# Router logits of the last pair but one as summed products on VectorE between the first expert tiles, in place of transposes and products on TensorE

### What is the reference?

```python
x = x + gnn(layernorm(x), adj, W, b)          # x: 3327 x 256, adj: 3327 x 3327, heads side by side
x2 = layernorm(x)
logits = x2 @ Wg + bg                         # 8 experts
scores = softmax(logits); e = argmax(scores)  # one expert per row, weighted by its score
h = relu(x2 @ W1[e] + b1[e]) @ W2[e] + b2[e]  # 256 -> 1024 -> 256
return x + h * score
```

### What does the change do?

The logits of pair 11 are now computed with `router(11, ...)` on VectorE: six of its sixteen summed products come behind the norm of pair 12 and ahead of the relus of tile 1, the other ten and the addition of the bias between those relus and `normalize_rows` of tile 2. The four transposes, the copy out of PSUM and the four products of pair 11 are gone, along with one of two buffers. Pair 12 keeps its way on TensorE: its transposes follow `hidden` of tile 1 and its products stand between the two halves of `output` of tile 0, as before.

```diff
             copy_fxT(1)
-            keep_turned(0)
             for i in range(EARLY_SLOTS):
                 relu_hT(i + 1, (i + 1) % FFN_RING)
                 if i == 0:
-                    keep_turned(1)
+                    keep_turned()
                 copy_fxT(i + 2)
...
             transpose_fx(1)
-            turn_last(0)
             for i in range(EARLY_SLOTS):
                 hidden(i + 1, (i + 1) // FFN_RING, (i + 1) % FFN_RING)
                 if i == 0:
-                    router_last(0)
-                    turn_last(1)
+                    turn_last()
                     pe.wait_ge(s_free, CHUNKS)
                 output(i, i % FFN_RING, at, 0, 4)
                 transpose_fx(i + 2)
                 if i == 0:
-                    router_last(1)
+                    router_last()
                 output(i, i % FFN_RING, at, 4, HB)
...
             finish_shifts(CHUNKS - 1)
+            router(CHUNKS - 2, 0, 6)
             for i in range(EARLY_SLOTS):
                 if i == 1:
-                    keep_last_logits(1)
+                    keep_last_logits()
                     choose(late, EARLY_K, TILES)
                 relu_hT(i + 1, (i + 1) % FFN_RING)
                 if i == 0:
-                    keep_last_logits(0)
+                    router(CHUNKS - 2, 6, DOTS)
                 normalize_rows(i + 2, (i + 2) // FFN_RING, (i + 2) % FFN_RING)
                 finish_rows(i, i // FFN_RING, i % FFN_RING)
```

More of the change, by code:

```diff
@@ L277, in build @@
         yb = cut2.take(D)
-        turned = [cut2.take(CT * D) for _ in range(2)]
-        turned = [t.rearrange("p (c k t) -> p c k t", c=CT, k=DK) for t in turned]
+        turned = cut2.take(CT * D).rearrange("p (c k t) -> p c k t", c=CT, k=DK)
         late = routing_buffers(Cut(scratch, SCRATCH), cut2, TILES, LATE_SLOTS)
@@ L288, in build @@
         p_gate = p_S[0:E, 0:D].rearrange("e (k p) -> e k p", k=DK)
-        p_log = [p_S[:, at:at + CT * E].rearrange("p (c e) -> p c e", e=E) for at in (64, 64 + CT * E)]
+        p_log = p_S[:, 64:64 + CT * E].rearrange("p (c e) -> p c e", e=E)
         p_hT = p_agg[1][:, :, :].rearrange("p c (j t) -> p (c j) t", t=P)
@@ L689, in slot_masks, with keep_turned @@
                                      scale=-1.0).then_inc(s_slotmask, 1)
-            def keep_turned(n):
-                act.wait_ge(s_T2, n + 1)
-                nc.scalar.activation(turned[n], p_T[0][:, :, :, :], ACT.Copy).then_inc(s_T2s, 1)
+            def keep_turned():
+                act.wait_ge(s_T2, 1)
+                nc.scalar.activation(turned, p_T[0][:, :, :, :], ACT.Copy).then_inc(s_T2s, 1)
             check(0, 0)
@@ L858, in project, with turn_last @@
                 last.then_inc(s_proj, 1)
-            def turn_last(n):
-                c = CHUNKS - 2 + n
+            def turn_last():
+                c = CHUNKS - 1
                 pe.wait_ge(s_xn2, c + 1)
[L863 to L866, removed]
+                pe.wait_ge(s_table, 1)
                 for j in range(CT):
@@ L870, in turn_last, with router_last @@
                 last.then_inc(s_T2, 1)
[L872 to L877, removed]
+            def router_last():
+                pe.wait_ge(s_T2s, 1)
+                pe.wait_ge(s_lowtop, len(GROUPS))
                 for j in range(CT):
                     for k in range(DK):
-                        last = nc.tensor.matmul(p_log[n][:, j, :], turned[n][:, j, k, :], wg_sb[:, k, :],
+                        last = nc.tensor.matmul(p_log[:, j, :], turned[:, j, k, :], wg_sb[:, k, :],
                                                 start=k == 0, stop=k == DK - 1)
@@ L1149, in router, with keep_last_logits @@
                     nc.vector.tensor_tensor(mine, mine, bg_sb[:, :, :], ALU.add).then_inc(s_logs, 1)
[L1151 to L1154, removed]
+            def keep_last_logits():
+                dve.wait_ge(s_log, 1)
+                c = CHUNKS - 1
+                nc.vector.tensor_tensor(logits[:, c * CT:(c + 1) * CT, :], p_log, bg_sb[:, :, :], ALU.add).then_inc(s_logs, 1)
             row_stats(0)
```

### What did one profiled run look like?

The page is one execution under the profiler, slowest core; times in us unless marked ns, Lnnn a source line. Parts: engine busy times, 40 slices in busy tenths (PEclk is TensorE's granted clock), DMA queues, the critical chain, the costliest instruction groups (busy, mean ns, idle before and its releaser), DMA issues.

```text
span 467.4 us, 8767 instructions
## 1 busy us (share of the span) xinstructions
PE 431.2 (92%) x2555; PEld 314.6 (67%) x2556; DVE 232.6 (50%) x929; ACT 184.8 (40%) x373; POOL 129.2 (28%) x238
## 2 busy tenths in 40 slices
PE   7999994998999998899987999999999999999990
PEld 5333442444444353689976987988989898898980
DVE  4789593944828668494555332333232333323230
ACT  4577948447266667033113921212222121212210
POOL 3547230201002010421332232424233342424330
PEclk9899997999999999999998999999999999999996
DMA  8999797277675758989444536464554646464500
GB/s 320 403 415 400 293 364 323 58 293 304 255 287 179 298 245 233 416 303 389 161 108 138 209 118 192 143 207 129 186 153 168 181 148 213 129 202 138 184 14 7
DMA packets 24525, 104.08 MB, mean 223 GB/s; under 512 B 6272, under 2 KB 8374, under 8 KB 18856
## 3 DMA queue, kind: packets, MB, share of 16 engines
q1 hardware_dynamic: 20232, 93.10, 55.0%
q0 software_dynamic: 4256, 10.49, 6.9%
HBM read 97.63 MB, written 7.53 MB: 225 GB/s over the span
## 4 chain that ended last, share of the span: by engine, by line
PE 74%; DMA 8%; DVE 8%; issue 6%; ACT 1%; POOL 1%; POOLq 0%; DVEq 0%; SPq 0%; ACTq 0%
PE p_agg L815 30%; PE p_y L1012 18%; PE p_agg L999 17%; DMA x_sb<-x_rows,row_in 7%; PE p_y L856 3%; PE p_T L902 3%; PE p_T L856 2%; DMA arena<-adj 1%; DVE x_sb L1421 1%; DVE reuse L1412 1%; DVE reuse L1432 1%; ACT arena L655 1%; DVE reuse L1427 1%; DVE reuse L1088 1%; PE p_S L880 0%
## 5 line engine op out<-in xcount | busy, mean ns | idle before, releaser
L815 PE MATMUL p_agg<-arena 128*128 128x512 bf16 (+1 forms) x728 | 158.9, 374 | 7.0 <-issue 3.9
L815 PEld LDWEIGHTS p_agg<-arena 128*128 128x128 f16 x728 | 68.1, 96 | 88.7 <-issue 12.8
L999 PEld LDWEIGHTS p_agg<-x_sb,arena 128*128 128x128 f32 x1024 | 119.4, 192 | 1.9 <-ACT x_sb L769 0.3
L1012 PE MATMUL p_y<-arena,reuse 128*128 x496 | 119.2, 384 | 0.7 <-DVE reuse L1412 0.7
L999 PE MATMUL p_agg<-x_sb,arena 128*128 128x128 f32 x1024 | 119.6, 275 | 0.0
L655 ACT ACTIVATE arena<-arena 128x1536 bf16<-128x1536 uint16 (+3 forms) x52 | 82.5, 1586 | 47.3 <-DMA arena<-adj 46.4
L1012 PEld LDWEIGHTS p_y<-arena,reuse 128*128 128x128 f32 x496 | 90.6, 193 | 10.7 <-issue 0.8
L548 POOL DMA_INDIRECT x_sb<-x_rows,row_in x33 | 35.0, 1059 | 146.1 <-DVE reuse L1432 144.1
L1412 DVE TENSOR_SCALAR reuse<-p_agg,b_now 128x128 f32<-128x128 f32 x128 | 36.0, 345 | 72.5 <-PE p_agg L999 72.5
L762 ACT ACTIVATE reuse<-p_agg,b_now 128x128 f32<-128x128 f32 x128 | 36.4, 367 | 90.1 <-PE p_agg L999 90.1
L1427 DVE TENSOR_TENSOR reuse<-p_y,x_sb 128x256 f32<-128x256 f32 x31 | 13.2, 425 | 73.7 <-PE p_y L1012 73.7
(11 more groups left out here) (155 smaller groups left out, 298.8 us busy)
## 6 DMA issues: line engine op xcount, KB each, us to landing
arena<-w_exp SPq DMA_DIRECT2D x33, 1024.0 KB, 5.2
arena<-adj SPq DMA_DIRECT2D x10, 1792.0 KB, 7.5
arena<-adj SPq DMA_DIRECT2D x10, 1536.0 KB, 11.2
arena<-w_exp SPq DMA_DIRECT2D x2, 3072.0 KB, 13.4
arena<-adj SPq DMA_DIRECT2D x6, 768.0 KB, 15.0
x_rows<-rows POOLq DMA_DIRECT2D x13, 258.0 KB, 3.2
arena<-adj SPq DMA_DIRECT2D x2, 1664.0 KB, 8.4
x_sb<-x SPq DMA_DIRECT2D x3, 768.0 KB, 16.6
```

The costliest lines, as they stand in the source:

```text
L815: last = nc.tensor.matmul(p_agg[b % 2][:, f, 0:WIDTHS[b]], parts[:, k, part, f * P:(f + 1) * P], adj_half[u][:, :, k - k0, :, 1], start=k ...
L999: last = nc.tensor.matmul(p_hT[:, j, :], w1_ring[slot][:, f * HID + j * P:f * HID + (j + 1) * P], fxT[:, f, :], start=f == 0, stop=f == DK ...
L1012: last = nc.tensor.matmul(p_y[:, 0:D], hT_sb[slot][:, j, :], arena[:, bass.ds(at + j * D, D)], start=j == 0, stop=j == HB - 1)
```

### How long did it take before?

| | |
|---|---|
| runs, median (lowest to highest) | 472.67 us (471.61 to 472.95) |
| the profiled execution: its own time, its span | 469.15 us, 467.4 us |
| PE busy over the span | 431.2 us (92%) |
| DVE busy | 232.6 us (50%) |
| ACT, POOL busy | 184.8 us (40%), 129.2 us (28%) |
| mean granted TensorE clock | 0.977 |
| chain that ended last | PE 74%, DMA 8%, DVE 8%, issue 6% |

### What happened to the run time?

Run time went up by 1.4%.

| | before | after the change |
|---|---|---|
| median (lowest to highest), 6 runs each | 471.95 us (468.79 to 472.95) | 477.62 us (475.62 to 480.66) |
| ratio, with its 95% interval | | 1.0139 (1.0086 to 1.0192) |
| profiled execution: own time, span | 469.15 us, 467.4 us | 480.21 us, 478.4 us |
| mean granted TensorE clock | 0.977 | 0.964 |
| DVE busy | 232.6 us | 237.6 us |

The change costs some 6 us: 5.7 by the medians, 6.6 by the ratio. The two profiled executions lie 11 us apart, more than the medians: one is among the fastest of its kernel, the other near the slowest. So the stretch of the change is compared by times measured from the start of `hidden` of tile 1 (213.49 us before, 216.16 us after); `hidden` of tile 0, ahead of which nothing was changed, is later by the same 2.67 us.

The account below looks back on a forecast made before the run. TensorE, running almost without a gap in program order, was taken to bound the stretch, with VectorE's rows of tile 2 now late. 3.2 + 1.6 = 4.8 us on 472.67 gave 477.5; likeliest 477.3 us, range 475.0 to 479.3.

Parts of the forecast that it names:

- The two terms of the sum: Around tile 2's transposes: 3.2 us for late normalized rows plus 1.6 us for a lower TensorE clock, 4.8 us together.
- VectorE hands over the rows late, by 3.2 us: Between the halves of tile 0's output: TensorE waits some 4 us for tile 2's normalized rows, transposing them 3.2 us later.
- the 0.8 us taken from TensorE goes into the wait: Removing pair 11's products readies TensorE about 0.8 us sooner, but it then only waits longer for tile 2's rows.
- the removed transposes give nothing: Pair 11's transposes on TensorE only filled a wait for ScalarE's copy, so removing them gains nothing.
- the clock falls behind the wait, for 1.6 us: Behind TensorE's new wait for tile 2's rows, a lower granted clock costs 1.6 us, as behind an earlier 3.39 us wait.
- nothing if the clock holds: Behind the new wait, the 1.6 us clock loss would be zero if TensorE's granted clock stayed up.
- no later slack takes the loss back: After tile 0, the next gather and remaining routing are paced by the tiles, so no later slack was seen.
- strongest way to end not slower: Later 3.39 us gather wait shrinks, clock holds in both places: about 470.9 us; chances 0.04 faster, 0.05 within 0.3%.

### Why was the prediction right, and by which numbers it was off?

**The main cause.** The change puts sixteen summed products on VectorE ahead of the normalized rows of tile 2, for which TensorE's program then stops. TensorE begins the transposes of those rows 2.89 us later than before, and goes on at half its granted clock, which costs a further 3.30 us. With the wait filled by ten matmuls of no use, the transposes were as late, but the clock stayed at 1.00 and the kernel took 474.04 us. With the last ten of the products moved behind the normalization, and the work otherwise the same, the time fell from 477.62 us (471.95 before) to 474.32 us (471.61 before in the same session), and tile 2's `hidden` stage was back at its old place. With the products added to the kernel before and nothing taken away, the transposes were late by the same 2.89 us.

**The time.** 477.3 us was forecast, in a range of 475.0 to 479.3; 477.62 was measured. The forecast added 4.8 us to 472.67; by medians the change costs 5.7 us, by the ratio 1.0139 about 6.6 us. That the forecast came within 0.3 us of the median is in part luck: the loss was forecast 0.9 us too small or more, and the time of the kernel before, from three runs, was 0.7 us higher than the median of six. The two terms of the sum were both off, in opposite directions: 2.89 us for 3.2, and 3.30 us for 1.6.

**That VectorE hands over the rows late, by 3.2 us.** Right in mechanism and near in size: 2.89 us. The sixteen products ran 0.345 us apart, without a gap, and TensorE waited 2.83 us, where some 4 us were forecast. Counted from the start of tile 1's `hidden`, the rows were ready 0.4 us sooner than forecast, and TensorE came 0.7 us later.

**That the 0.8 us taken from TensorE goes into the wait, and the removed transposes give nothing.** The conclusion is right, and the sum was too kind. The transposes stood in a wait for ScalarE's copy: from the transposes of tile 1's rows to `hidden` of tile 1 it is 0.86 us with the change and 0.85 before. TensorE began tile 0's output only 0.20 us sooner (4.76 us behind the start of tile 1's `hidden`, 4.96 before). The freed time turned into a gap of 0.49 us ahead of that output; it is there in every kernel without the small stages and in neither profile of before. The program reads tile 0's expert number at that place, behind a wait for pair 12's rows, and products that ran before it could hide the read. That this is the cause is not shown; for a read of that number on VectorE it was (10.40 us from tile 1's `hidden` to `finish_rows` with the read behind ten products, 9.76 with the read ahead of them).

**That the clock falls behind the wait, for 1.6 us.** This is the term that was mis-sized, by half: 3.30 us in the first profile, 3.00 in the second. The 1.6 us were read off one group of eight entries behind another wait. But here the half clock also covered the transposes and the eight small products behind the wait (2.05 us from the start of the transposes to the output, 1.03 before), the output itself (3.55 us to `hidden` of tile 2, 1.81 before) and the beginning of `hidden` (4.11 us to the next output, 3.57 before). With the wait filled by matmuls of no use the clock stayed at 1.00, and 2.7 us came back by `hidden` of tile 2, 3.25 by the output behind it. The Trainium skill, "TensorE: Matmul & The Clock Gate", Part 1, says of this clock that "the default state is throttled, and activity releases the throttle"; both profiles of the change agree, with 0.50 behind the wait and 1.00 again after 6.7 and 6.0 us of work.

**That the clock is uncertain ("nothing if the clock holds").** The doubt was in place. It fell in both profiles of the change (wait 2.83 us) and held in the one profile of the kernel with the products added (wait 2.72 us), whose median lies 2 us lower. How near the edge it is shows in the first profile of the change: the clock fell only in the last 0.1 us of the wait.

**That no later slack takes the loss back.** It held, apart from 0.33 us: tile 3's rows, for which TensorE's weight load had waited 0.55 us, now cost it 0.21 us. The loss was 5.86 us at `hidden` of tile 3 in the first profile and 5.70 in the second. The forecast's strongest way to end not slower, that the later wait of 3.39 us for a gather shrinks by itself and the clock holds, did not come: that wait was 4.74 and 3.94 us in the two profiles of the change, and 3.39 and 2.69 us in two profiles of the kernel before. It varies too much between executions to be tied to the change.

**What stays open.** With the ten products moved and the expert number read ahead of them, tile 3's `hidden` stage was 0.08 us sooner than before, yet the kernel took 473.48 us against 471.03, ratio 1.0052 (1.0015 to 1.0089); the kernel before against itself gave 0.9978 (0.9953 to 1.0003). So some 2 us are lost elsewhere (0.7 to 4.2 by the interval). A stretch between tile 10's and tile 11's `hidden` stages is 1.26 us longer in that kernel and 0.7 to 0.9 us longer with the change; VectorE waits there for a gathered row block that lands late. The rest, and the cause, were not found, and single profiles do not show them: from `hidden` of tile 1 to the end it is 255.9 us in that kernel, and 253.9 and 256.8 us in the two profiles of the kernel before.

### What carries over to other kernels?

Work moved to an engine that is half idle was paid here at its next hand-over, not by its share of busy time (VectorE was 50% busy): look for what the bound engine's program waits for next, and put the work behind that. When the bound engine may come out of a wait at the lower clock, price that beside the wait (3.30 us beside 2.89 here), and over everything that runs until the clock is back, not over one group. Put a read of a value into a register ahead of a block of work: behind ten products it delayed VectorE's next step by 0.64 us, though the kernel's time did not show it.

### What did the runs show of the hardware?

- A gap of 2.83 us in TensorE's work was followed by half the clock in two executions of two, and the clock fell 0.1 us before the gap ended in one and 0.7 us in the other; one of 2.72 us, at the same place but with small stages in front in place of short gaps, was not, in the one execution profiled. In the kernel with the wait filled, a later wait of 3.35 us was followed by the usual length of the output (1.89 us), while one of 3.39 us in the kernel before doubled it (3.54 us). The second profile of the kernel before has waits of 2.69 us (output 1.89 us behind it) and 2.99 us (3.62 us). The length of a wait alone does not tell whether the clock falls.
- At 0.50 of the clock, eight output entries took 3.76 us and eight small products 1.71 us, against 1.89 and 0.96. The weight loads slowed with them: 3.11 us for the eight of the output, against 1.60.
- The read of an expert number that stood behind a block of VectorE work put 0.89 us between the end of that work and the next instruction; read ahead of the block, 0.25 us. The Trainium skill, "DMA: Bandwidth & Descriptors", section "Latency and other measured facts", gives about 600 ns as the floor of `tensor_load`. If the program's `value_load` is that instruction, which no run here shows, the 0.64 us between the two fit it.
- A gather issued some 1.2 us behind a 1 MB load of weights was waited for between 2.69 and 4.74 us by TensorE in eight profiles of six kernels. The kernel before, unaltered, had 3.39 and 2.69 us, and the change 4.74 and 3.94: single profiles vary by 0.7 us or more, too much to lay a difference to what was changed.
